# Inverse roots of the q/k and layer norms by logarithm, exponential and one Newton step on ScalarE and GpSimd, with a new order of the steps

**Profiler page.** One profiled execution on the slowest core, in us unless ns is written; L12 is line 12 of the kernel. 1 busy time (PEld: TensorE's weight loads), 2 busy tenths in 40 slices (PEclk: granted clock), 3 DMA queues, 4 the chain that ended last, 5 costly groups with the idle time before them and its releaser, 6 DMA issues. The chain is left out here.

```text
span 2542.6 us, 72760 instructions; the slowest of 8 cores (2533.2 to 2542.6 us)
## 1 busy us (share of the span) xinstructions
PE 2272.1 (89%) x25237; PEld 1792.3 (70%) x25237; DVE 2136.7 (84%) x5611; ACT 1791.9 (70%) x3201; POOL 1530.8 (60%) x1483
## 2 busy tenths in 40 slices
PE   5999989999899998999989999899997888887777
PEld 4777767777777777777777777777774567675666
DVE  7799998999889998898989999899973398878876
ACT  2678877878777887788778888787873256674544
POOL 4566665766666666676656766666650086666553
PEclk8899999999999999999999999999997899998988
DMA  5011011111111111110111011111110011211100
GB/s 157 27 33 29 27 55 43 29 29 31 51 44 30 30 29 49 46 32 27 30 52 45 27 33 29 50 43 33 29 28 26 1 49 46 62 50 59 54 19 26
DMA packets 56090, 101.03 MB, mean 40 GB/s; under 512 B 8394, under 2 KB 25938, under 8 KB 54067
## 3 DMA queue, kind: packets, MB, share of 16 engines
q1 hardware_dynamic: 55732, 96.37, 12.9%
HBM read 36.45 MB, written 0.13 MB: 14 GB/s over the span
## 5 line engine op out<-in xcount | busy, mean ns | idle before, releaser
L974 POOL TENSOR_TENSOR qk<-qk,inv 128x512 f32<-128x512 f32 x468 | 474.0, 1045 | 246.6 <-DVE inv L682 246.6
L968 POOL TENSOR_TENSOR qk<-raw,scratch 128x512 f32<-128x512 f32 x468 | 588.8, 1280 | 34.5 <-PE bank L339 26.2
L980 POOL TENSOR_TENSOR scratch<-scratch,rinv 128x512 f32<-128x512 f32 x234 | 244.5, 1046 | 430.0 <-DVE rinv L780 422.8
L731 DVE TENSOR_TENSOR scratch<-bank,tab 128x256 f32<-128x256 f32 x936 | 351.1, 416 | 126.4 <-ACT scratch L527 77.0
L327 PE MATMUL bank<-w_hi,x_hi 128*128 128x512 f32 x702 | 331.6, 472 | 43.5 <-POOL x_lo L960 34.1
L527 ACT ACTIVATE scratch<-bank 128x512 f32<-128x512 f32 x468 | 277.3, 595 | 132.0 <-DVE sums L739 93.1
L534 ACT ACTIVATE qz<-bank 64x512 f32<-64x512 f32 x468 | 275.4, 588 | 73.8 <-PE bank L339 71.1
L339 PE MATMUL bank<-identf,qk 128*128 128x128 f32 x1872 | 289.9, 291 | 31.7 <-POOL qk L974 16.2
L721 DVE TENSOR_TENSOR raw<-bank,tab 128x512 f32<-128x512 f32 x468 | 311.0, 680 | 6.3 <-ACT scratch L527 3.2
L739 DVE TENSOR_REDUCE sums<-scratch 128x8 f32<-128x512 f32 x468 | 305.5, 673 | 0.0
L395 PE MATMUL bank<-pT,v_area 128*64 128x64 f32 x7488 | 281.0, 230 | 26.3 <-issue 25.0
(11 more groups left out here) (120 smaller groups left out, 4122.9 us busy)
## 6 DMA issues: line engine op xcount, KB each, us to landing
v_area<-v_area SPq DMA_DIRECT2D x234, 192.0 KB, 2.4
wraw<-w_qkv_dram SPq DMA_DIRECT2D x12, 1536.0 KB, 8.2
v_area<-v_area SPq DMA_DIRECT2D x105, 128.0 KB, 2.3
wo<-w_o_dram SPq DMA_DIRECT2D x12, 512.0 KB, 5.6
w<-w_dram SPq DMA_DIRECT2D x12, 341.0 KB
trig_sb<-trig_dram SPq DMA_DIRECT2D x1, 1536.0 KB, 19.5
w<-w_dram SPq DMA_DIRECT2D x12, 128.0 KB
xm<-x_t_dram SPq DMA_DIRECT2D x1, 1024.0 KB, 5.2
```

The lines of the kernel that those rows point to most:

```text
L731: last = nc.vector.tensor_tensor(heads(sinp[:, i, :])[:, :, o * half:(o + 1) * half], heads(banks[bank_of.qk[i]][:, :])[:, :, (1 - o) * ha ...
L968: nc.gpsimd.tensor_tensor(qk[:, i, :], cosp[:, i, :], sinp[:, i, :], ALU.add).then_inc(rope_done[i], 1)
L974: nc.gpsimd.tensor_tensor(heads(qk[:, i, :]), heads(qk[:, i, :]), per_head(rnorm[:, i, :]), ALU.mult).then_inc(norm_done[i], 1)
```

**Timings so far.**

- time, median of 3 runs: 2547.99 us (2546.61 to 2584.74)
- profiled execution, its own time: 2544.48 us
- its span, slowest core: 2542.6 us (cores 2533.2 to 2542.6)
- TensorE busy, matmul / weight load: 2272.1 us (89%) / 1792.3 us (70%)
- VectorE busy: 2136.7 us (84%)
- ScalarE busy: 1791.9 us (70%)
- GpSimd busy: 1530.8 us (60%)
- first stack (block 0): from about 50 to about 1990 us
- second stack (block 1): from about 2100 us to the end

**Reference program.**

```python
def attn_layer(x, Wqkv, qs, ksc, Wo):
    q, k, v = split_heads(x @ Wqkv)                      # 16 heads of 64
    q = l2norm(q) * qs;  k = l2norm(k) * ksc             # l2norm(t) = t / max(norm(t), 1e-12)
    q = q * cos * scale + rotate_half(q) * sin * scale
    k = k * cos * inv + rotate_half(k) * sin * inv
    out = local_attention(q, k, v)                       # windows of 32, each sees itself and the one before
    return out @ Wo                                      # softmax of 8 q.k under a band mask

def ffn_layer(x, g, bln, W1, b1, W2, b2):
    mu = x.mean(-1, keepdims=True)
    var = ((x - mu) ** 2).mean(-1, keepdims=True)
    xn = (x - mu) / jnp.sqrt(var + 1e-05) * g + bln
    a, gate = jnp.split(xn @ W1 + b1, 2, -1)             # 341 each
    return a * jax.nn.gelu(gate, approximate=False) @ W2 + b2

def stack(x, ...):                                       # L0_ffn
    for i in range(6):
        x = attn_layer(shift_tokens(x), ...) + x
        x = ffn_layer(shift_tokens(x), ...) + x
    return x

x = x + 0.5 * stack(_layernorm(x))
x = x + causal_attention(_layernorm(x))                  # 2048 tokens, one head of 128
x = x + 0.5 * stack(_layernorm(x))
```

**Patch.**

- The ten root steps on VectorE go. GpSimd floors the sums, ScalarE takes their logarithm and then exp(-0.5 ln s) as a guess, and GpSimd makes one Newton step of four operations.
- The halo of k (kT) and of v (vs) is zeroed once at the start and no longer at the first tile of every layer.
- ScalarE's table loads are written by hand: one set for logarithm and exponential, one for gelu.
- All engines have new lists, the same order in both blocks, and a new table of banks.

Of the lists only the new `full_step` is shown here, also where its lines stand as context in the diff; `short_step` now has the same order, with a second part of the weights. The lines taken away from the lists and the semaphores' declarations are left out.

```diff
@@ -230,12 +233,12 @@
         Banks = namedtuple("Banks", "qk v q k s p o y mean var spread gate up down")
-        BANKS = [Banks(qk=[0, 4, 5, 2], v=[4, 4], q=[0, 7], k=[7, 3], s=[2, 3],
-                  p=[7, 3], o=[6, 1], y=7, mean=1, var=6, spread=4,
-                  gate=6, up=2, down=7),
-                 Banks(qk=[2, 7, 0, 1], v=[4, 5], q=[2, 7], k=[7, 5], s=[6, 4],
-                  p=[4, 6], o=[6, 3], y=3, mean=3, var=0, spread=4,
-                  gate=1, up=5, down=5)]
+        BANKS = [Banks(qk=[3, 0, 6, 4], v=[2, 6], q=[0, 2], k=[7, 0], s=[0, 4],
+                  p=[2, 5], o=[7, 1], y=1, mean=7, var=2, spread=5,
+                  gate=5, up=7, down=7),
+                 Banks(qk=[3, 0, 6, 4], v=[2, 6], q=[0, 2], k=[7, 0], s=[0, 4],
+                  p=[2, 5], o=[7, 1], y=1, mean=7, var=2, spread=5,
+                  gate=5, up=7, down=7)]
...
@@ -292,6 +295,10 @@
+        def root_of(norm, ln):
+            cols = slice(0 if norm is not None else ROOTS - 1, ROOTS if ln is not None else ROOTS - 1)
+            return cols, norm.norm_root if norm is not None else ln.ln_root
...
@@ -351,7 +358,8 @@
             def scores(b, h):
-                done(pe, halo_done, b)
+                if not b.first:
+                    pe.wait_ge(halo_done, b.n - b.L + 1)
                 done(pe, qz_done[h], b)
                 done(pe, kt_done[h], b)
                 bank = take_bank(pe, bank_of.s[h], (sub_done[h], b.n + 2))
...
@@ -379,9 +387,7 @@
                 done(pe, pt_done[h], d)
                 done(pe, vt_done[h], d)
                 pe.wait_ge(v_moved[h], (d.n + 1) * 16)
-                if d.first:
-                    pe.wait_ge(halo_zeroed, d.L + 2)
-                else:
+                if not d.first:
                     pe.wait_ge(v_carried, (d.n - d.L) * 16)
                 if h == PV_FIRST[blk]:
                     for wl in range(2):
...
@@ -429,7 +435,7 @@
-                pe.wait_ge(root_done, (f.ln_root + 1) * ROOT_STEPS + 1)
+                pe.wait_ge(root_done, f.ln_root + 2)
...
@@ -463,57 +469,64 @@
             def full_step(at):
+                run(at[2], transpose_k, 1)
                 run(at[4], spread)
+                run(at[3], p_times_v, 0)
                 run(at[2], transpose_q, 1)
+                run(at[4], ffn_gate)
+                run(at[2], transpose_q, 0)
                 run(at[2], transpose_k, 0)
+                run(at[3], project_out)
+                run(at[2], scores, 1)
+                run(at[3], mean)
+                run(at[2], scores, 0)
+                run(at[3], variance)
+                run(at[2], project_v, 1)
+                run(at[4], ffn_up)
+                run(at[2], project_v, 0)
+                run(at[0], project_qk, 0)
                 run(at[0], project_qk, 1)
+                run(at[4], ffn_down)
                 run(at[2], transpose_p, 1)
+                run(at[0], project_qk, 3)
                 run(at[0], project_qk, 2)
                 run(at[2], transpose_p, 0)
+                run(at[2], p_times_v, 1)
...
+        loaded = []
+        def use_tables(name):
+            if loaded[-1:] != [name]:
+                nc.scalar.preload_act_table_set(name)
+                loaded.append(name)
...
@@ -538,28 +551,43 @@
                 last.then_inc(qz_done[h], 1)
             def halo(b):
+                if b.first:
+                    return
                 for h in range(HALVES):
                     before(act, s_done[h], b)
-                if not b.first:
-                    if b.n == 1:
-                        act.wait_ge(ld_rest, REST_LOADS * 16)
-                    for h in range(HALVES):
-                        before(act, kt_done[h], b)
-                    nc.scalar.activation(kT[:, :, 0:WINDOW], kT[:, :, TILE:TILE + WINDOW], ACT.Copy,
-                                         scale=reb[:, 0:1]).then_inc(halo_done, 1)
-                else:
-                    nc.scalar.activation(kT[:, :, 0:WINDOW],
-                                         identf[:, 0:WINDOW].unsqueeze(1).broadcast_to([P, PAIRS, WINDOW]), ACT.Copy,
-                                         scale=0.0).then_inc(halo_done, 1)
+                    before(act, kt_done[h], b)
+                if b.n == 1:
+                    act.wait_ge(ld_rest, REST_LOADS * 16)
+                nc.scalar.activation(kT[:, :, 0:WINDOW], kT[:, :, TILE:TILE + WINDOW], ACT.Copy,
+                                     scale=reb[:, 0:1]).then_inc(halo_done, 1)
             def place_k(b, h):
                 done(act, tk_done[h], b)
-                done(act, halo_done, b)
+                before(act, s_done[h], b)
+                if not b.first:
+                    act.wait_ge(halo_done, b.n - b.L + 1)
                 nc.scalar.activation(kT[:, h * PPH:(h + 1) * PPH, WINDOW:],
                                      banks[bank_of.k[h]][:, :].rearrange("p (j t) -> p j t", t=TILE),
                                      ACT.Copy).then_inc(kt_done[h], 1)
+            def log_sums(norm, ln):
+                if norm is not None or ln is not None:
+                    cols, r = root_of(norm, ln)
+                    use_tables("natural_log_exp_and_others")
+                    act.wait_ge(floor_done, r + 2)
+                    act.wait_ge(guess_done, r + 1)
+                    nc.scalar.activation(root_t[:, cols], root_s[:, cols], ACT.Ln).then_inc(log_done, 1)
+
+            def first_guess(norm, ln):
+                if norm is not None or ln is not None:
+                    cols, r = root_of(norm, ln)
+                    use_tables("natural_log_exp_and_others")
+                    act.wait_ge(log_done, r + 2)
+                    act.wait_ge(root_done, r + 1)
+                    nc.scalar.activation(guess[:, cols], root_t[:, cols], ACT.Exp, scale=-0.5).then_inc(guess_done, 1)
+
             def exponentials(c, h):
+                use_tables("natural_log_exp_and_others")
                 done(act, sub_done[h], c)
                 nc.scalar.activation(pb[:, h, :], pb[:, h, :], ACT.Exp, scale=QK_SCALE).then_inc(exp_done[h], 1)
...
@@ -597,6 +625,7 @@
+                use_tables("gelu_and_others")
...
@@ -608,44 +637,48 @@
             def full_step(at):
+                run(at[1], squares, 0)
+                run(at[3], place_v, 0)
+                run(at[3], place_p, 1)
+                run(at[1], squares, 2)
                 run(at[3], place_p, 0)
+                run(at[2], place_k, 1)
                 run(at[1], squares, 3)
+                run(at[3], place_o)
                 run(at[2], place_q, 1)
+                run(at[2], place_q, 0)
                 run(at[2], place_k, 0)
+                run(at[4], gelu)
+                run(at[3], ln_squares)
                 run(at[2], exponentials, 1)
                 run(at[2], exponentials, 0)
+                run(at[1], halo)
+                log_sums(at[1], at[3])
+                run(at[2], place_v, 1)
+                first_guess(at[1], at[3])
+                run(at[0], squares, 1)
...
@@ -736,26 +769,9 @@
             def sum_squares(a, i):
                 done(dve, sq_done[i], a)
+                if a.norm_root >= 1:
+                    dve.wait_ge(floor_done, a.norm_root + 1)
                 nc.vector.tensor_reduce(ssq[:, i, :], heads(sq[:, i % 2, :]), AX_X, ALU.add).then_inc(ssq_done[i], 1)
             def row_max(c, h):
                 done(dve, s_done[h], c)
-            def root(norm, ln, k):
...
@@ -779,12 +795,6 @@
-            def zero_v_halo(d):
-                if d.first:
-                    for h in range(HALVES):
-                        before(dve, pv_done[h], d)
-                    nc.vector.memset(vs[0:WINDOW, :, :], 0.0).then_inc(halo_zeroed, 1)
...
@@ -802,6 +812,8 @@
+                if e.ln_root >= 1:
+                    dve.wait_ge(floor_done, e.ln_root + 1)
...
@@ -846,89 +858,67 @@
             def full_step(s, at):
                 run(at[0], round_x)
                 if s == 0:
                     dve_norm_scale(dve, 0, range(1, CHUNKS))
                 run(at[2], less_max, 0)
                 run(at[2], sum_of_exp, 1)
+                run(at[2], inverse_sum, 1)
+                run(at[4], hidden)
+                run(at[2], sum_of_exp, 0)
+                run(at[2], inverse_sum, 0)
+                run(at[4], add_ffn)
+                run(at[0], sum_squares, 0)
+                run(at[0], sine, 1)
                 run(at[0], cosine, 1)
+                run(at[0], sum_squares, 1)
+                run(at[0], cosine, 0)
+                weights(s, 0)
+                run(at[3], over_deviation)
+                run(at[0], sum_squares, 3)
+                run(at[0], cosine, 3)
+                run(at[0], sine, 3)
                 run(at[0], sine, 0)
+                run(at[0], sine, 2)
+                run(at[0], sum_squares, 2)
+                run(at[2], add_attention)
+                run(at[0], cosine, 2)
+                run(at[2], less_mean)
+                run(at[1], row_max, 1)
```

(165 more changed lines are left out.)

96 lines of the change are left out of this document (removed).

**Outcome.** Faster: a run takes 5.3% less time than it did.

The changed kernel took 2423.61 us (median of 4 executions, 2421.58 to 2469.97), 0.9465 of the time of before, with a 95% interval of 0.9337 to 0.9594. The profiled execution's span is 2422.8 us, where before it was 2542.6 us.

A forecast was written before the change was run, and what follows sets the result against it. TensorE's unchanged work of about 18.1 us per step was taken as what is left in block 0. Some 90 us there plus 5 to 10 us in block 1 gave 2548 - 97 = about 2450 us, range 2385 to 2545.

The forecast's parts named there:

- VectorE and TensorE are both near their limits: Block 0 steps of about 19.3 us: TensorE busy 94%, VectorE 89%, each losing the rest waiting for links between them.
- The ten root steps are 2.7 us of VectorE, and GpSimd and ScalarE have room for their replacement: Per block 0 step: VectorE loses 2.7 us, falling to about 75% busy; GpSimd gets 1.3 us, ScalarE about 0.5 us.
- The new chain hides: Floor, logarithm, exponential, four products: 2.5 to 4 us, behind some ten microseconds of TensorE projections before the next key transposition.
- TensorE's own work is 18.1 us per step, unchanged: Block 0: most of 1.2 us idle goes, leaving 18.4 us per step, 0.9 us less, some 90 us over 100 steps.
- Block 1 gains a little: Second half-step, with more waits on long chains: 5 to 10 us allowed there, as it loses its own order.
- case of a slower kernel: GpSimd's strict order delays key transposition, 0.8 us more per step, and block 1 suffers: 2630 us; slower by over 2%, 0.13.

**Why the time came out as it did, and where the prediction was right or wrong.**

The forecast was 2450 us, faster by some 97 us; the kernel took 2423.61 us against 2547.99 us before, some 124 us less. The direction and the range held, but part of that is luck, as the total hides two misses in opposite directions: the first stack (block 0) gained 165.4 us and not 90, and the second (block 1) lost 45.7 us where a gain of 5 to 10 us was allowed for. With block 1 put back as it was the kernel took 2376.89 us, which lies below the forecast range of 2385 to 2545 us.

**The main cause of the outcome** is block 0, and there two parts of the change in nearly equal shares. In block 0 alone, with block 1 as it was:

| block 0 | old root on VectorE | new root |
|---|---|---|
| old lists and banks | 1928.3 us | 1840.0 us |
| new lists and banks | 1837.2 us | 1761.5 us |

The new root by itself took off 88 us, the new lists and banks by themselves 91 us, both together 167 us, nearly the sum of 179 us. Neither needs the other. Lists and banks were not separated. Zeroing the halos once is part of all three numbers and was not measured by itself; where it was all that was left of the change, in block 1, the time was 522.0 us against 525.5.

The two parts shorten a step in different ways. Busy time of TensorE by windows, before, and what its share makes of a step (block 0's time over 100):

```profile
500.00:1500.00 1000.00, 939.50 (x10948) 744.86 (x10945) 893.66 (x2347) 792.02 (x1394) 659.11 (x640) 0.99 0.13 36
```

| one step of block 0 | length | TensorE busy | TensorE idle |
|---|---|---|---|
| before | 19.3 us | 18.1 us | 1.2 us |
| new root alone | 18.4 us | 17.9 us | 0.5 us |
| new lists and banks alone | 18.4 us | 17.0 us | 1.4 us |
| both | 17.6 us | 17.0 us | 0.6 us |

The new root takes away idle time of TensorE, about 0.7 us with either lists. The new lists and banks take away busy time, 0.9 to 1.1 us with either root, for the same matmuls, and leave the idle time where it was or add to it.

**"VectorE and TensorE are both near their limits": right.** VectorE was busy 17.2 us and TensorE 18.1 us of a 19.3 us step. Relieving VectorE alone shortened the step by 0.9 us, and so did the new lists and banks alone.

**"The ten root steps are 2.7 us of VectorE, and GpSimd and ScalarE have room for their replacement": right.** GpSimd's five operations took 0.22 to 0.29 us each, 1.27 us together (forecast 1.3 us), ScalarE's two 0.43 us (forecast 0.5 us), and ScalarE's table loads stayed at two per step (113 in 57 steps, 1283 ns each): the logarithm and the exponential share a set, and both stand on the same side of the gelu. GpSimd is busy 14.0 us per step (forecast 14). VectorE came to 15.1 us and not 14.5; about 0.2 us of the difference are casts that got longer, see the last section.

**"The new chain hides": right, with little to spare.** Timeline of the kernel after, one step:

```profile
1015.20 0.15 DVE L826 TENSOR_SCALAR sums<-bank 128x1 f32<-128x1 f32 x1
1016.60 0.29 POOL L971 TENSOR_SCALAR root_s<-sums 128x33 f32<-128x33 f32 x1
1017.45 0.21 ACT L579 ACTIVATE root_t<-root_s 128x33 f32<-128x33 f32 x1
...
1018.04 0.22 ACT L587 ACTIVATE guess<-root_t 128x33 f32<-128x33 f32 x1
...
1019.98 0.26 POOL L996 TENSOR_TENSOR inv<-root_u,guess 128x33 f32<-128x33 f32 x1 [0.21 <-POOL root_u L994]
...
1021.19 4.23 POOL L1002 TENSOR_TENSOR qk<-qk,inv 128x512 f32<-128x512 f32 x4
...
1022.96 0.66 PE L346 MATMUL bank<-identf,qk 128*128 128x128 f32 x4
```

From the last sum (end at 1015.35) to the root (end at 1020.24) it takes 4.9 us, where 2.5 to 4 us had been estimated; the first key transposition starts at 1022.96, 0.7 us behind the first of the four normalised parts, and waits for none of them. Some ten microseconds of other TensorE work had been counted between the variance and that transposition; here it is 7.6 us from the last sum. Wrongly placed, the chain doesn't hide at all: with the new root in block 0's old lists, the logarithm behind the placing of v and the floor ahead of the probabilities, block 0 took 2682.5 us. Moving those operations a few places gave 1840.0 us.

**"TensorE's own work is 18.1 us per step, unchanged": wrong, and this is the step that undersized the gain.** It set a floor of about 18.1 us, so that only the 1.2 us of idle time could go, and most of that was put down to the new order. But the new lists and banks alone left 1.4 us idle, and what they saved was busy time. The same matmuls showed 17.0 us busy per step after the change, and with the new lists and banks alone too; with the new root alone they showed 17.9 us. The single matmuls of the large groups hardly changed: those of probabilities and v have a mean of 228 ns before and after, those of the scores 225 ns. What fell is the time in which at least one is in work, so more of them overlap. TensorE's weight load fits the step better: its busy time per step stayed at 14.4 us, and its listed waits fell from 4.0 to 2.2 us, about the 1.7 us that the step became shorter by. With one part of the change at a time they came to about 3.0 us (root alone) and 2.8 us (lists and banks alone), with steps between the two.

The Trainium skill, "TensorE: Matmul & The Clock Gate" (section "Part 2: What happens when you issue a matmul", its steps on drain and on overlap), says that the drain of one matmul overlaps the fill of the next, so that only an isolated one pays for it. The smaller busy time of the same matmuls agrees with that, 18.1 against 17.0 us; that the fall is all due to fill and drain was not measured by itself.

**"Block 1 gains a little": wrong, with the wrong sign.** The forecast knew that block 1 gets an order not its own, but took only a smaller gain from it, and a loss only in its case of a slower kernel. With block 1 put back as it was and block 0 left changed, the kernel took 2376.89 us, 47 us less than the changed one, with a block 1 of 522.0 us. The lists and banks are most of what costs: with the old root they lengthened block 1 from 522.0 to 589.3 us, with the new root from 549.2 to 571.2 us. Block 1 has only three or four tiles in five steps of a layer, and each tile must leave a layer before it enters the next; no engine is busy more than 81% there. Relieving VectorE gave nothing by itself (with the old lists the new root cost 27 us in the places tried; it saved 18 us only with the new ones). That every wait in a fixed list counts in such a block is the reading that fits, and it is argued rather than shown: VectorE's waits for the feed-forward's result, for the attention's and for the spread root rose from 5.9, 19.0 and 11.6 us to 52.4, 45.7 and 38.6 us. Which position in which list, or which bank, does this was not isolated.

**What to carry to other kernels.**

- Where two engines are both busy some 90% of a step, don't take the busier one's busy time as a floor. TensorE's matmul busy time fell here from 18.1 to 17.0 us per step for the same matmuls in another order; the busy time of its weight load stayed at 14.4 us, and its waits followed the gain.
- A list of operations that is good for a full pipeline isn't good for one with gaps. Keep the two apart: the changed kernel with its old second half was 2376.89 us against 2423.61 us.
- When small operations are handed to another engine that works in a fixed order, ask of each place what it holds up. Seven operations of 0.3 us at most made a step 7.5 us longer in one set of places and 0.9 us shorter in another.

**What the runs showed of the hardware.**

A small VectorE operation can stand still while GpSimd works. In the kernel before, the first squaring of the root took 0.97 us in most steps and the second 0.20 us, on the same 33 columns. Timeline of the kernel before, VectorE, with GpSimd's operation of that moment in the fence behind it:

```profile
1020.55 0.18 DVE L669 TENSOR_SCALAR inv<-root_t 128x33 int32<-128x33 int32 x1
1020.77 0.97 DVE L672 TENSOR_TENSOR root_t<-inv 128x33 f32<-128x33 f32 x1
...
1023.09 0.20 DVE L672 TENSOR_TENSOR root_t<-inv 128x33 f32<-128x33 f32 x1
```

```profile
1020.64 1.04 POOL L980 TENSOR_TENSOR scratch<-scratch,rinv 128x512 f32<-128x512 f32 x1 [3.17 <-DVE rinv L780]
```

GpSimd's product starts 0.13 us ahead of the squaring and ends at 1021.68 us; the squaring ends at 1021.74 us, right behind it. The Trainium skill, "SBUF — State Buffer" (section "Who interferes with whom"), says that a VectorE instruction with two inputs in SBUF contends with a GpSimd instruction that reads SBUF, as does a cast or copy in a two-port mode, and that the one that starts second waits for the whole of the first. The two ends agree with that. The two squarings took 1.13 us per step together and not 0.39, so about 0.7 us of the 2.7 us taken off VectorE were waiting of this kind.

It goes with the place and not with the operation. With the old root in block 0's new lists both squarings took 0.19 us in the mean, and the shift of the integer guess took 0.73 us, where it had taken 0.18; timeline of that kernel, ends at 1019.09 and 1019.12 us:

```profile
1018.35 0.74 POOL L1187 TENSOR_TENSOR tab<-trig_sb,scales 128x256 f32<-128x256 f32 x1
1018.37 0.75 DVE L818 TENSOR_SCALAR root_t<-root_s 128x33 int32<-128x33 int32 x1
```

So taking the squaring away didn't remove the cause: after the change casts are hit, the rounding of the weights with a mean of 780 ns (414 before) and that of x with 359 ns (269 before). Timeline of the kernel after, a rounding of x that ends at 1015.87 us, behind GpSimd's sum at 1015.79 us:

```profile
1014.49 1.30 POOL L958 TENSOR_TENSOR qk<-raw,scratch 128x512 f32<-128x512 f32 x1
...
1015.26 0.61 DVE L748 CAST x_hi<-xA 128x128 fp32r<-128x128 f32 x1
```
